# Two-layer attention and mixing network: heads copied earlier, head additions moved into the normalisation, last branch at the end

### What is the reference?

```python
xn = _layernorm(x, axis=-1)
# attention of layer 0
qkv = jnp.einsum('bsc,cf->bsf', xn, Wqkv) + bqkv
attn = softmax(jnp.einsum('bqd,bkd->bqk', q, k) * scale)
attn_out = jnp.einsum('bqc,cf->bqf', jnp.einsum('bqk,bkd->bqd', attn, v), Wo) + bo
# mixing branch of layer 0, per token, four streams of 128 columns
H_res = sinkhorn_log(H_res_logits)             # 50 row and column normalisations
H_res = (1.0 - g) * I + g * H_res
x_pre = jnp.einsum('btnc,btn->btc', x_streams, H_pre)
y = x_pre @ W_branch
x_mixed = jnp.einsum('btij,btjc->btic', H_res, x_streams)
y_distributed = jnp.einsum('btc,btn->btnc', y, H_post)
x = x + attn_out + (x_mixed + y_distributed)
# layer 1: attention of 32 heads with low-rank keys and values, and a linear map with routed low-rank parts
```

### What was edited?

ScalarE copies the heads of a unit (`oT`) ahead of the unit's fourth exponential, and no longer after its shares. In VectorE's schedule, the first maximum of a unit moves from half step +0 to +2 and the second from +5 to +6, and the additions of the heads of tiles 8 to 11 move from the mixing (steps 68, 68, 70, 71) to half steps 64, 64, 66 and 67 of the normalisation. The branch of the last unit (input, its copy, the branch, its copy) leaves its place before the last unit's turns: its input is made between the partial products, the branch after them, both in PSUM bank 5. The store of `y` is waited for in the next stages. The diff, whole:

```diff
--- before.py
+++ after.py
@@ -569,8 +569,8 @@
                 sp.dma_start(f32(low[:]), src).then_inc(m.ffn_in, 16)
             sp.dma_start(m.xn_s, xn[:, TB:NT, :]).then_inc(later, 16)
             sp.wait_ge(y_ok, 4)
-            sp.dma_start(m.y_s, y[:, TB:NT, :]).then_inc(later, 16)
-            sp.wait_ge(later, 32)
+            sp.dma_start(m.y_s, y[:, TB:NT, :]).then_inc(m.y_stored, 16)
+            sp.wait_ge(later, 16)
 
         @block.gpsimd
         def _(pool):
@@ -642,11 +642,11 @@
             between = {0: [(weights, 0)], 1: [(maximum, 2)], 3: [(maximum, 3)], 4: [(gates, 0)], 5: [(later_head, 0)],
                        6: [(invert, t) for t in range(UQ)]}
             for t in range(UQ, NT):
-                at = FIRST_MAX + PER_UNIT * (t // UQ - 1) + 5 * (t % UQ)
+                at = FIRST_MAX + PER_UNIT * (t // UQ - 1) + (2, 6, 10, 15)[t % UQ]
                 between.setdefault(at, []).append((maximum, t))
                 between.setdefault(min(at + 7, HALVES - 1), []).append((invert, t))
             for t in range(NT - UQ):
-                between.setdefault(FIRST_MAX + PER_UNIT * (t // UQ + 1) + (1, 1, 3, 4)[t % UQ], []).append((add_heads, t))
+                between.setdefault(FIRST_MAX + PER_UNIT * (t // UQ + 1) + ((1, 1, 3, 4) if t < NT - 2 * UQ else (-3, -3, -1, 0))[t % UQ], []).append((add_heads, t))
 
             weights_max(0)
             dve.wait_ge(logs_ok, 2)
@@ -725,11 +725,11 @@
 
             def turn_xp(n):
                 act.wait_ge(xp_mm, n + 1)
-                act.activation(y[:, UQ * n:UQ * n + UQ, :].rearrange("p t d -> p (t d)"), bank[0][:], ACT.Copy).then_inc(xpT_ok, 1)
+                act.activation(y[:, UQ * n:UQ * n + UQ, :].rearrange("p t d -> p (t d)"), bank[0 if n < UNITS - 1 else 5][:], ACT.Copy).then_inc(xpT_ok, 1)
 
             def take_y(n):
                 act.wait_ge(y_mm, n + 1)
-                act.activation(y[:, UQ * n:UQ * n + UQ, :].rearrange("p t d -> p (t d)"), bank[1][:], ACT.Copy).then_inc(y_ok, 1)
+                act.activation(y[:, UQ * n:UQ * n + UQ, :].rearrange("p t d -> p (t d)"), bank[1 if n < UNITS - 1 else 5][:], ACT.Copy).then_inc(y_ok, 1)
 
             def product(e):
 
@@ -750,7 +750,7 @@
             for unit in range(UNITS + 1):
                 for qt in range(UQ):
                     if unit:
-                        if qt == 0:
+                        if qt == 0 and unit < UNITS:
                             take_y(unit - 1)
                         for j in TURNS[qt]:
                             n = TB * (unit - 1) + j
@@ -760,6 +760,9 @@
                             act.activation(pT[:, n % PT_SLOTS, :], bank[n % 2][:], ACT.Copy).then_inc(t_ok, 1)
                             if unit == UNITS and j % 2:
                                 product(j // 2)
+                        if qt == UQ - 1:
+                            act.wait_ge(pv_mm, TB * unit)
+                            act.activation(oT[:], bank[6][:], ACT.Copy).then_inc(o_ok, 1)
                     if unit < UNITS:
                         t = UQ * unit + qt
 
@@ -778,15 +781,13 @@
                             if qt:
                                 high, low = m.right[0][qt - 1]
                                 weight_high(high[:], low[:])
-                if unit:
-                    act.wait_ge(pv_mm, TB * unit)
-                    act.activation(oT[:], bank[6][:], ACT.Copy).then_inc(o_ok, 1)
-                if unit < UNITS:
+                if unit < UNITS - 1:
                     turn_xp(unit)
             for e in range(TB // 2, (NS + 1) * len(BY_ACT)):
                 product(e)
-                if e == SHARE_SLOTS:
-                    weight_high(dn_h[:], dn_l[:])
+            turn_xp(UNITS - 1)
+            weight_high(dn_h[:], dn_l[:])
+            take_y(UNITS - 1)
 
         @block.tensor
         def _(pe):
@@ -797,13 +798,13 @@
                     pe.wait_ge(t_ok, TB * n)
                 for k in range(UQ):
                     for j in range(NS):
-                        last = pe.matmul(bank[0][:, k * P:(k + 1) * P], shares[:, k, j, :], m.ident[:], start=j == 0, stop=j == NS - 1)
+                        last = pe.matmul(bank[0 if n < UNITS - 1 else 5][:, k * P:(k + 1) * P], shares[:, k, j, :], m.ident[:], start=j == 0, stop=j == NS - 1)
                 last.then_inc(xp_mm, 1)
 
             def branch(n):
                 pe.wait_ge(xpT_ok, n + 1)
                 for k in range(UQ):
-                    last = pe.matmul(bank[1][:, k * P:(k + 1) * P], y[:, UQ * n + k, :], wbr[:], start=True, stop=True)
+                    last = pe.matmul(bank[1 if n < UNITS - 1 else 5][:, k * P:(k + 1) * P], y[:, UQ * n + k, :], wbr[:], start=True, stop=True)
                 last.then_inc(y_mm, 1)
 
             def scores(t):
@@ -839,10 +840,11 @@
                         if qt == 0:
                             if unit == 1:
                                 pe.wait_ge(w_in, 48)
-                            branch(unit - 1)
+                            if unit < UNITS:
+                                branch(unit - 1)
                             pe.wait_ge(p_exp, UQ * unit)
                             turn(0)
-                            pe.wait_ge(y_ok, unit)
+                            pe.wait_ge(y_ok, min(unit, UNITS - 1))
                             turn(1)
                         for j in WEIGHS[qt]:
                             n = TB * (unit - 1) + j
@@ -869,11 +871,14 @@
             for n, t in enumerate(BY_ACT):
                 for j in range(NS + 1):
                     e = (NS + 1) * n + j
+                    if e == SHARE_SLOTS:
+                        branch_in(UNITS - 1)
                     pe.wait_ge(part_ok, NS * (e + 1))
                     if j == 0:
                         pe.matmul(bank[2 + n][:], m.ones[0:1, :], bo[:], start=True, stop=False)
                     pe.matmul(bank[2 + n][:], m.ident[:], slots[:, e % SHARE_SLOTS, :, :].rearrange("p i d -> p (i d)"), start=False,
                               stop=j == NS).then_inc(part_mm, 1)
+            branch(UNITS - 1)
 
 
 def layer1_inputs(nc, a, m, bank, b):
@@ -1293,6 +1298,8 @@
             hidden(0)
             for t in range(TQ, TB):
                 high_xT(t)
+            if first:
+                act.wait_ge(m.y_stored, 16)
             high_latent(0)
             hidden(1)
             for d in range(1, 2 * TQ):
@@ -1714,6 +1721,7 @@
             if b == B - 1:
                 sp.dma_start(out[0].rearrange("(t p) c -> p t c", p=P), m.acc[:, 0:TB, :]).then_inc(stored, 16)
             if mixes_later:
+                sp.wait_ge(m.y_stored, 16)
                 later_loads(0)
             for it in range(ITERS - 1):
                 loads(it, it + 1, tiles_of.get(it, ()) if mixes_later else ())
@@ -2060,7 +2068,7 @@
         m.v_s = internal("v_parts", (B, P, 2, TB, KV_HEADS, D))
         m.tmp_s = internal("tmp_parts", (P, S))
         m.xn_s, m.y_s = internal("xn_later", (P, TB, HID)), internal("y_later", (P, TB, D))
-        m.ffn_in, m.ffn_hi, m.copied = (ctx.enter_context(nc.semaphore(n)) for n in ("ffn_in", "ffn_hi", "copied"))
+        m.ffn_in, m.ffn_hi, m.copied, m.y_stored = (ctx.enter_context(nc.semaphore(n)) for n in ("ffn_in", "ffn_hi", "copied", "y_stored"))
         m.w_hi, m.wq_in, m.wq_ok, m.wo_in = ([ctx.enter_context(nc.semaphore(f"{n}{b}")) for b in range(B)]
                                              for n in ("w_hi", "wq_in", "wq_ok", "wo_in"))
         m.stored = [[ctx.enter_context(nc.semaphore(f"stored{b}_{i}")) for i in range(KV_SLOTS)] for b in range(B)]
```

### Where does the old version spend its time?

One profiled execution on the slowest core, in us unless ns is written; L12 is line 12 of the kernel. 1 busy time (PEld: TensorE's weight loads), 2 busy tenths in 40 slices (PEclk: granted clock), 3 DMA queues, 4 the chain that ended last, 5 costly groups with the idle time before them and its releaser, 6 DMA issues. The chain is left out here.

```text
span 2321.9 us, 34666 instructions
## 1 busy us (share of the span) xinstructions
PE 2221.4 (96%) x11190; PEld 1808.9 (78%) x11190; DVE 1541.8 (66%) x3818; ACT 1069.9 (46%) x2282; POOL 1016.8 (44%) x1124
## 2 busy tenths in 40 slices
PE   6899899999999999999997989999999999999998
PEld 5554687888888888888885777888888888888886
DVE  6778576777677777767575474656666666666565
ACT  2456234545544454545453332545454545444454
POOL 5341814444445353758583012434444443435241
PEclk9999999999999999999999999999999999999999
DMA  9600573010101011011201373010101010101000
GB/s 344 219 1 9 225 275 112 10 63 10 63 24 49 27 46 36 36 53 37 66 7 42 159 286 121 10 64 9 63 9 63 9 63 9 63 17 56 27 33 32
DMA packets 74168, 165.26 MB, mean 71 GB/s; under 512 B 4721, under 2 KB 38897, under 8 KB 67442
## 3 DMA queue, kind: packets, MB, share of 16 engines
q1 hardware_dynamic: 73650, 162.95, 19.9%
q10 hardware_dynamic: 432, 1.32, 0.1%
HBM read 113.40 MB, written 72.61 MB: 80 GB/s over the span
## 5 line engine op out<-in xcount | busy, mean ns | idle before, releaser
L1873 DVE TENSOR_TENSOR pT<-psum,pT 128x512 fp32r<-128x512 f32 x576 | 387.3, 689 | 257.4 <-ACT pT L1921 255.1
L1773 POOL TENSOR_TENSOR probs_even<-probs_even,rinv 128x1024 f32<-128x1024 f32 (+2 forms) x192 | 241.0, 1255 | 537.3 <-DVE rinv L1864 537.3
L1921 ACT ACTIVATE pT<-psum 128x512 fp32r<-128x512 f32 x576 | 331.3, 597 | 311.8 <-PE psum L1982 311.7
L1859 DVE CUSTOM_DVE_ANT_0 psum<-psum,causal 128x256 f32<-128x256 f32 (+7 forms) x512 | 385.9, 767 | 34.3 <-PE psum L98 30.5
L1912 ACT ACTIVATE probs_even<-psum,nmax 128x1024 f32<-128x1024 f32 (+3 forms) x256 | 204.5, 799 | 247.4 <-DVE nmax L1859 244.0
L1773 POOL TENSOR_TENSOR probs_odd<-probs_odd,rinv 128x896 f32<-128x896 f32 (+2 forms) x192 | 198.6, 1042 | 264.1 <-DVE rinv L1864 264.0
L96 PE MATMUL psum<-keys,q 128*128 128x512 f32 (+3 forms) x768 | 265.6, 346 | 3.7 <-DVE q L1814 2.8
L98 PE MATMUL psum<-keys,q 128*128 128x512 f32 (+3 forms) x768 | 262.0, 341 | 0.0
L97 PE MATMUL psum<-keys,q 128*128 128x512 f32 (+3 forms) x768 | 261.9, 341 | 0.0
L96 PE MATMUL psum<-pT,vals 128*128 128x512 f32 x576 | 256.4, 445 | 4.6 <-DVE pT L1873 0.7
L1912 ACT ACTIVATE probs_odd<-psum,nmax 128x896 f32<-128x896 f32 (+3 forms) x256 | 176.6, 690 | 144.0 <-DVE nmax L1859 141.1
(11 more groups left out here) (304 smaller groups left out, 4429.1 us busy)
## 6 DMA issues: line engine op xcount, KB each, us to landing
wq<-wq_copy SPq DMA_DIRECT2D x16, 1024.0 KB, 4.8
k_parts<-kv_out SPq DMA_DIRECT2D x32, 512.0 KB, 3.8
v_parts<-kv_out SPq DMA_DIRECT2D x32, 512.0 KB, 3.7
wo<-wo_copy SPq DMA_DIRECT2D x16, 1024.0 KB, 4.8
keys<-k_parts SPq DMA_DIRECT2D x32, 512.0 KB, 4.7
vals<-v_parts SPq DMA_DIRECT2D x64, 256.0 KB, 3.1
acc<-in_x SPq DMA_DIRECT2D x4, 1024.0 KB, 12.3
xn_later<-xn SPq DMA_DIRECT2D x1, 2048.0 KB, 14.8
```

What stands on the lines that cost most here:

```text
L1773: pool.tensor_tensor(p, p, rinv[:, u, h:h + 1].to_broadcast([P, (TB - u) * P]), ALU.mult).then_inc(p_ok, 1)
L1859: dve.tensor_tensor_reduce(out=row, in0=row, in1=causal[:, S - n:S], scale=-1.0, scalar=-2 * MASKED, op0=ALU.add, op1=ALU.min, accum_out=n ...
L1873: dve.tensor_tensor(pT[:, n % PT_SLOTS, 1, :], bank[T_BANK + n % 2], f32(pT[:, n % PT_SLOTS, 0, :]), ALU.subtract).then_inc(t_lo, 1)
L1921: act.activation(pT[:, n % PT_SLOTS, 0, :], bank[T_BANK + n % 2], ACT.Copy).then_inc(t_hi, 1)
```

### How fast was the old version?

| | |
|---|---|
| median of 3 runs | 2329.18 us (2323.96 to 2331.67) |
| the profiled execution: its own time, its span | 2323.69 us, 2321.9 us |
| busy in the span: TensorE / VectorE / ScalarE / GpSimd | 96% / 66% / 46% / 44% |
| chain that ended last, by engine | PE 35%, DVE 2%, ScalarE 1%, "issue" 1% |
| 140 to 160 us: TensorE / VectorE / ScalarE busy, granted clock | 17.39 / 15.44 / 17.18 us, 1.00 |
| 160 to 180 us | 19.37 / 13.26 / 8.76 us, 0.91 |
| 180 to 200 us | 16.20 / 17.44 / 7.64 us, 0.83 |
| 200 to 220 us | 19.06 / 20.00 / 16.40 us, 1.00 |
| 220 to 240 us | 12.93 / 14.03 / 8.55 us, 0.91 |

### What was predicted before the run?

No engine was taken as full: a ring of TensorE, ScalarE and VectorE sets the pace per unit of four tiles. 13.5 - 5.5 = 8.0 us, less 0.8, gave 7.2 us: 2322.0 us, range 2316.0 to 2328.0.

### Did it help?

Run time stayed within half a per cent, down by 0.45%.

The changed kernel takes 2316.45 us (median of seven runs, 2311.71 to 2318.21), the kernel before 2326.09 us in the same comparison. The ratio is 0.9955 with a 95% interval of 0.9941 to 0.997: 10.5 us faster, 7 to 14 with the interval (the two medians alone differ by 9.6 us). The profiled span went from 2321.9 to 2313.7 us.

What follows compares the result with a forecast made beforehand.

Steps and rivals of the forecast that it cites:

- a boundary between units: Ends of units 1 and 2: branch input starts 3 to 3.5 us earlier in each; two boundaries give about 6.2 us.
- the mix: Mixing matrix after unit 3: finished at 193.2 us before, put at 189.2, with four additions of at most 0.75 us moved ahead.
- ScalarE's products: ScalarE's first product, which waits for the mixing matrix: start at 189.3 instead of 202.75 us, 13.5 us earlier.
- The tail: End of the stage: branch input 4.5, branch 1.1, last copy 0.6 replacing the last addition's 0.7; 5.5 us paid back.
- The 0.8 us taken off: Deduction of 0.8 us for TensorE idling before the mix and the y store running ahead of the next stage's loads.
- The strongest way to the other side: Mix no earlier, VectorE still waiting for head products, tail paying 5.5 us in full: about 2335 us; slower had chance 0.07.

### Why the prediction got the direction and fell short in size

**What happened.** The kernel went from 2326.09 to 2316.45 us; by the ratio (0.9955, interval 0.9941 to 0.997) it became 10.5 us faster. 7.2 us had been forecast, 2322.0 us; of the 5.6 us between that and 2316.45, 3.1 are the kernel before itself, which had been put at 2329.18 us. The stage that is changed, taken from unit 0's branch input (the products that add up the scaled streams of the first four tiles) to VectorE's first instruction of the next stage, went from 130.47 to 119.52 us, 10.95 us less. The main cause is that TensorE no longer stands still at the end of units 1, 2 and 3 (a unit is four tiles of 128 tokens) until ScalarE has copied the heads, the weighed values that TensorE projects next. That counts twice: the waits of 2.08, 2.36 and 3.80 us shrink to 0, 0 and 0.69 us, and the half clock that came with each of them (granted clock 0.52, 0.53 and 0.51 in the stretches behind them, the third from within the wait on) is gone. The kernel before with its waits left in place, but filled with matmuls that nobody reads, kept the full clock and saved 5.0 us in this stage by the clock alone (its ratio of 0.996 would be 9 us; the rest lies outside the stage and isn't explained). With the early copy of the heads as the only change, the stage saved 7.6 us, against 10.95 us with the whole change.

**The step that failed: the size of a boundary between units, where the slow clock behind the wait was left out.** The prediction gave each of the two boundaries after units 1 and 2 a gain of 3.1 us, counting the idle time of VectorE and the head start that the copy gets, read at the end of unit 3. Measured from unit 0's branch input, the branch input of unit 1 ends 4.0 us earlier and that of unit 2 7.6 us earlier, so 3.8 us each instead of 3.1. What was left out is the clock. From the start of the first head products to the end of the branch input (by the start of the matmul behind it) it was 7.05 us in unit 1 of the kernel before and is 5.3 us now, with the same instructions: 2.84 and 4.58 us became 1.88 and 3.73. TensorE's waits were only 2.08 and 2.36 us there, not the 3.80 of unit 3, so that 3.1 us was too much for the waiting and too little for waiting and clock together; that it came within 0.7 us of the 3.8 is in part luck. The row of the branch input at 4.50 us had been read as the price of the work; it was the price at a clock that was half for its first 1.6 us (granted clock 0.51 from 188.5 to 195.4 us, 1.00 from 195.4 on). The profile before had the hint in its lines by stretch, a granted clock of 0.91 and 0.83 in the two stretches after 160 us. The Trainium skill, in "TensorE: Matmul & The Clock Gate", section "HAM oscillation — how this bites in real kernels", describes kernels in which a wait between groups of matmuls drops the clock again and again; this trace agrees, with one stretch at half clock at each of the three waits (granted clock 0.52, 0.53 and 0.51).

**The mixing matrix (the mix) came 5.9 us earlier, not 4.0.** The forecast had VectorE follow TensorE and pay for the four additions that move into the normalisation. That is what it did: its last maximum came 8.6 us earlier, and 2.6 us went to the additions (four of about 0.66 us). The mechanism was right. The miss is in the main that of the boundaries, carried along: they gave 7.6 us where 6.2 had been put. The 4.0 us themselves don't follow from the forecast's own terms, as 6.2 less at most 3.0 for the additions is 3.2 or more.

**ScalarE's products started 15.5 us earlier, not 13.5,** since they wait for the mix, as forecast (2.27 us in the profile after). With the last branch put back in its old place, the rest of the change kept, the first product started 2.8 us later.

**The tail, from the first product to the end of the stage, paid back 4.5 us, not 5.5** (31.5 us before, 36.0 after). Branch input, branch and the last copy stand at the end, as forecast, but the branch input takes 3.73 us there at the full clock, where 4.5 had been taken from the row that ran in part at the low clock. So the move of the last branch, by itself, won 2.8 us and lost 4.5.

**The 0.8 us taken off for idling before the mix and for the store** did not show. The granted clock is 1.00 from 188.5 to 195.4 us though TensorE waits 1.92 us shortly before, and the start of layer 1's attention keeps 11.4 of the 11.65 us by which the stage's end came earlier (both counted from VectorE's first maximum of the stage).

The three misses, 2.0 us at the products, 1.0 in the tail and 0.8 taken off, make up the 3.8 us between 7.2 and the 10.95 us of the profile.

**What the parts are worth.** In the whole change, undoing the early copy costs 5.1 us, undoing the place of the four additions 5.4 us, undoing the maxima 2.2 us, and undoing the move of the last branch costs nothing: the stage gets 1.8 us shorter. These don't add up to 10.95, because the parts overlap and lean on each other. The later maxima shorten the wait even with the late copy (to 1.10 and 1.38 us at the ends of units 1 and 2), and the clock stays full there: of the 7.6 us that the first two boundaries give, the later maxima without the early copy give 5.3 and the early copy without the later maxima 6.7. The additions matter because the last head products need the banks that they free: left behind the mix, they hold TensorE for 5.16 us. The strongest way to the other side had been that VectorE would still wait and the mix would come no earlier; it didn't happen, as VectorE's waits for head products fell from 5.5 us in all to 0.2.

**What stays open.** How the maxima alone, in the kernel before, would do to the end of the stage was not run. Nor was the store of `y` waited for at the end of the stage again: after the change it starts at 221.32 us and takes 2.9 us to land, while VectorE begins the next stage at 222.13, so waiting there would cost some 2 us by an estimate from these rows. That putting the last branch back is faster than the whole change stands on one profile each (117.75 against 119.52 us); the ratios don't separate them.

### What carries over to other kernels?

When TensorE stands still between matmuls (here for 2.08 to 3.80 us), look at the granted clock during the wait and behind it, and take the durations of the same instructions from a place at full clock: the gain of removing the wait is the wait and what the slow work after it cost. A copy that frees the next engine goes ahead of work that only fills a later need, and what frees a PSUM bank belongs ahead of long work on the same engine. Filling a wait with matmuls that nobody reads is a cheap test of how much of a loss is the clock, if the filling is no longer than the wait.

### What did the runs show of the hardware?

Waits of 2.08, 2.36, 2.81, 3.80 and 5.16 us of TensorE in this stage each came with a stretch at half clock; waits of 0.69, 1.10 and 1.38 us did not. Nor did a wait of 1.92 us in the changed kernel (before 185.08 us) and one of 2.00 us ahead of unit 0's branch input in the kernel before (granted clock 1.00 from 103.7 to 109 us). The fall can come when TensorE is busy again: at the end of unit 1 the wait ended at 129.52 us, and the slow stretch lies from about 130.4 to 133.9 us. At the end of unit 3 it came within the wait: the clock was down from 188.5 us, and the wait ended at 190.20 us. The four matmul instructions of two head products took 3.78 us at half clock and 1.88 to 1.98 us at the full one. The 32 small matmul instructions of the branch input took 4.46 to 4.58 us where the first of them ran at half clock and the rest at the full one, and 3.73 us where all ran at the full clock.
